# Gated cross-attention with a mixture of experts on 8 cores: a reordered front, key rows placed by a maximum over one element, one context load issued later

## The chip, the cores and the metric

The kernel runs on the 8 cores of one Trainium2 chip. Each core computes 4 of the 32 batches and exchanges nothing with the others. The time is device microseconds of the slowest core. A core has TensorE (PE; PEld is its weight load), VectorE (DVE), ScalarE (ACT), GpSimd (POOL) and SyncE (SP), each with an instruction stream of its own, and 16 DMA engines that serve the queues into which SP and ACT issue transfers. Semaphores tie the streams together.

## The reference, cut to what matters

```python
x = x + tanh(g_xattn) * xattn(layernorm(x), ctx, ctx)   # x (32, 56, 128), ctx (32, 1500, 96)
x = x + tanh(g_ffn) * moe(layernorm(x))                  # 8 experts, hidden 512, the top 2 weighted

def xattn(query, key, value):       # 16 heads of 8
    q, k, v = query @ Wq + bq, key @ Wk + bk, value @ Wv + bv
    return softmax(q k^T / sqrt(8)) v @ Wo + bo
def moe(x):                         # top-2 gates, renormalised
    h = gelu(x @ W1 + b1); return sum_e g_e * (h_e @ W2_e + b2_e)
```

## The kernel before, in words

**Attention of one batch.** The 1500 keys are 12 tiles of 125, in 3 groups of 4 tiles (500 keys). A *key job* projects one group (L1058, or L1064 to L1067 in three passes for batches 2 and 3), a *value job* projects one group of values in four matmuls per pass (L1098). A softmax needs the row maximum first: a *max job* multiplies 128 (head, query) rows with 500 keys (L1087), and VectorE reduces the result (L797). Seven row blocks and three groups make the maxima of a batch. For batch 0 the first four row blocks come as six jobs of two banks each. The negated maxima are transposed (L810, L815) and laid as one more row under the queries in `q_quad` by four small instructions: on VectorE in batch 0 (`place_row`, L822), on ScalarE in the others (L667).

**Units.** The real scores come in 24 *units* per batch (L1133, two matmuls): units 0 to 11 are the 12 key tiles for the first eight heads, units 12 to 23 the same tiles for the other eight. Their left operand is `keys`, where each quad of heads has the high part of the keys, the low part and the high part again, one above the other. These rows are copied from `key_h` and `key_l` by SP's DMAs (L444): for batch 0 there are six of 62.5 KB for each of the three groups (quads 0 and 1, units 0 to 11), and then six of 187.5 KB for quads 2 and 3 (units 12 to 23). So unit 4 waits for the second six, unit 8 for the third six and unit 12 for the six large ones. Each group of six waits until GpSimd has written `key_l` (L559). Batches 1 to 3 have twelve large copies each. ScalarE takes exp of each unit (L740); up to three units may be scored ahead of it. Six units at a time are multiplied with the values (*weigh*, L1148). The units are followed by the experts' two layers (L1220, L1236).

**Order.** Everything is in one order written by hand. `FRONT` lists what stands between the first projections and unit 0. `WORK` has one string for each unit of each batch: what PE issues behind that unit (m max, v value, k key, w weigh, c round a context part for the three-pass keys, r row, h hidden layer, g gates and others). All engines follow the same order in their own streams.

**The front.** `x` is normalised (L778 to L787, with GpSimd's power at L499), transposed (L1248), copied by ScalarE (L658), projected (L1254) and spread into the masked `q_h` (L992 on VectorE for the first eight heads, L508 on GpSimd for the rest). Before it PE runs `WARM` matmuls on zeros (L1242).

**The context.** `ctxT` has two buffers. Batch 2's context (562.5 KB) goes into batch 0's buffer: ScalarE issues that load (L731) behind the last value job of batch 0. It is first read by the c job of batch 2 (L676).

## Time and profile before

| | us |
|---|---|
| median of 3 runs (133.11 to 134.4) | 134.2 |
| the profiled execution | 132.51 |
| span of its slowest core (core 2) | 130.7 |
| spans of the 8 cores | 128.5 to 130.7 |
| unit 0 starts (core 0) | 18.78 |
| unit 12 starts (core 0, core 2) | 30.99, 31.52 |
| last group of matmuls starts (core 0, core 2) | 119.37, 119.88 |

The profile's page is of core 2. Starts are from the span's start of the core named. The granted clock of TensorE is 0.994 to 1.000 on every core. "Idle before" in a row is time in which the engine stood still ahead of the instruction, with the one that ended it.

### The profile page before, as it was taken

The numbers are of one execution on the slowest core, as the hardware profiler recorded it, in microseconds if no ns is written. First come the engines' busy times: TensorE is split into PE (matmuls) and PEld (weight loads), VectorE is DVE, ScalarE is ACT, GpSimd is POOL, SyncE is SP. The second block draws the span as 40 slices with busy tenths as digits, with TensorE's granted clock in tenths as the row PEclk, the third lists the DMA queues.
The fourth block names the chain that finished last, engine by engine and source line by source line (L and its number), as shares of the span: only waits on it lengthen the run. The fifth ranks groups of instructions, "written<-read, shape, count | busy, mean of one in ns | idle before, by whom it ended". The sixth has DMA issues, their size and how long they took to land.

```text
span 130.7 us, 3795 instructions; the slowest of 8 cores (128.5 to 130.7 us)
## 1 busy us (share of the span) xinstructions
PE 122.2 (94%) x1480; PEld 107.7 (82%) x1480; DVE 87.6 (67%) x200; ACT 88.1 (67%) x195; POOL 53.4 (41%) x70
## 2 busy tenths in 40 slices
PE   5899977699999999999999999999999899999980
PEld 5757936679788898988889898889999799999980
DVE  5839978299898887865856892595753476585440
ACT  3258587498889789998879779988666931178000
POOL 5449687028999969685294010005000012200000
PEclk9999999999999999999999999999999999999997
DMA  4992459995999579968949995890000000000000
GB/s 95 207 250 49 99 89 246 216 198 118 207 225 189 161 145 193 225 147 197 311 150 196 238 206 109 218 380 15 0 0 5 0 0 3 5 18 0 0 0 23
DMA packets 5632, 16.77 MB, mean 128 GB/s; under 512 B 1327, under 2 KB 2956, under 8 KB 5614
## 3 DMA queue, kind: packets, MB, share of 16 engines
q1 hardware_dynamic: 5214, 15.68, 50.2%
q10 hardware_dynamic: 400, 0.85, 2.6%
q8 instruction: 12, 0.20, 0.6%
q14 instruction: 6, 0.05, 0.1%
HBM read 7.15 MB, written 0.11 MB: 56 GB/s over the span
## 4 chain that ended last, share of the span: by engine, by line
PE 80%; SPq 5%; DMA 5%; DVE 4%; issue 1%; POOL 1%; ACT 1%; POOLq 0%
PE work_ps L1133 17%; PE pv_ps L1148 16%; PE work_ps L1087 12%; PE work_ps L1220 11%; PE work_ps L1236 11%; PE misc_ps L1098 5%; SPq L444 5%; DMA keys<-key_h 5%; DVE keys L980 2%; PE misc_ps L1064 1%; PE misc_ps L1067 1%; PE misc_ps L1065 1%; POOL key_l L559 1%; PE misc_ps L1160 1%; PE pv_ps L1058 1%
## 5 line engine op out<-in xcount | busy, mean ns | idle before, releaser
L797 DVE TENSOR_REDUCE part_max<-work_ps 128x1 f32<-128x500 f32 (+1 forms) x78 | 51.9, 710 | 18.0 <-PE work_ps L1087 17.5
L740 ACT ACTIVATE prob_all<-work_ps 125x448 f32<-125x448 f32 x96 | 46.9, 548 | 10.4 <-PE work_ps L1133 9.5
L1133 PEld LDWEIGHTS work_ps<-q_quad,keys 97*125 97x125 f32 x192 | 30.7, 187 | 8.8 <-issue 3.5
L1133 PE MATMUL work_ps<-q_quad,keys 97*125 97x224 f32 x192 | 35.2, 283 | 2.5 <-DMA keys<-key_h 1.8
L1087 PE MATMUL work_ps<-key_h,q_h 128*128 128x500 f32 x84 | 30.6, 412 | 0.0
L1148 PE MATMUL pv_ps<-prob_all,val_gelu 125*17 125x112 f32 x768 | 21.5, 260 | 0.0
L1148 PEld LDWEIGHTS pv_ps<-prob_all,val_gelu 125*17 125x17 f32 x768 | 17.4, 97 | 2.7 <-issue 0.8
L559 POOL TENSOR_TENSOR key_l<-key_full,key_h 128x500 fp32r<-128x500 f32 x12 | 15.0, 1260 | 8.0 <-ACT key_full L654 7.5
L1220 PE MATMUL work_ps<-x2T,w 128*128 128x112 f32 x128 | 16.4, 275 | 0.0
L1087 PEld LDWEIGHTS work_ps<-key_h,q_h 128*128 128x128 f32 x84 | 14.2, 191 | 2.2 <-issue 1.3
L1220 PEld LDWEIGHTS work_ps<-x2T,w 128*128 128x128 f32 x128 | 15.3, 192 | 0.0
L499 POOL TENSOR_TENSOR rstd<-var_eps,minus_half 112x1 f32<-112x1 f32 x4 | 2.2, 550 | 24.0 <-DVE var_eps L782 24.0
L1098 PE MATMUL misc_ps<-query_w,ctx_gelu 97*125 97x128 f32 x88 | 11.4, 272 | 0.0
L1098 PEld LDWEIGHTS misc_ps<-query_w,ctx_gelu 97*125 97x125 f32 x88 | 10.6, 187 | 0.2
L532 POOL TENSOR_TENSOR lexp<-euler,logit 112x8 f32<-112x8 f32 x2 | 3.3, 1650 | 15.9 <-DVE logit L881 15.9
L931 DVE SCALAR_TENSOR_TENSOR x_out<-work_ps,gates_all,x_out 112x128 f32<-112x128 f32 x16 | 5.6, 350 | 6.2 <-PE work_ps L1236 5.8
L522 POOL TENSOR_TENSOR q_quad<-q_mix,query_w 96x224 fp32r<-96x224 f32 x16 | 8.5, 559 | 1.1 <-ACT q_mix L725 1.1
L569 POOL TENSOR_TENSOR ctx_l<-ctx_gelu,ctx_h 97x500 fp32r<-97x500 f32 x6 | 7.5, 1256 | 2.1 <-ACT ctx_h L676 2.1
L547 POOL TENSOR_TENSOR key_h<-key_full,zero 128x500 fp32r<-128x500 f32 x6 | 6.1, 1018 | 5.5 <-ACT key_full L654 5.5
L681 ACT ACTIVATE val_gelu<-misc_ps 125x512 f32<-125x512 f32 x11 | 6.6, 600 | 2.5 <-PE misc_ps L1098 2.4
L1236 PE MATMUL work_ps<-w,ctx_gelu 128*112 128x128 f32 x64 | 8.0, 274 | 0.1
L667 ACT ACTIVATE q_quad<-max_rows 1x128 fp32r<-1x128 f32 (+1 forms) x24 | 7.0, 294 | 1.0 <-DVE max_rows L815 0.6
(121 smaller groups left out, 141.9 us busy)
## 6 DMA issues: line engine op xcount, KB each, us to landing
keys<-key_h SPq DMA_DIRECT2D x28, 187.5 KB, 4.0
w<-W_dram SPq DMA_DIRECT2D x8, 512.0 KB, 8.3
keys<-key_l SPq DMA_DIRECT2D x14, 187.5 KB, 4.1
ctx_gelu<-ctxT_dram SPq DMA_DIRECT2D x2, 562.5 KB, 6.6
keys<-key_h SPq DMA_DIRECT2D x12, 62.5 KB, 2.9
ctx_gelu<-ctxT_dram SPq DMA_DIRECT2D x3, 187.5 KB, 4.4
ctx_gelu<-ctxT_dram ACTq DMA_DIRECT2D x1, 562.5 KB, 6.5
keys<-key_l SPq DMA_DIRECT2D x6, 62.5 KB, 2.7
```

The lines of the kernel that those rows point to most:

```text
L522: last = nc.gpsimd.tensor_tensor(out=q_quad[b % 2][0:3 * QR, g].rearrange("p (h q) -> p h q", q=NQ), in0=q_mix[:, g:g + 1, tokens].to_broa ...
L559: nc.gpsimd.tensor_tensor(out=key_l[b % 2][:, tiles].rearrange("c t p -> c (t p)"), in0=key_full[:, i % NG], in1=key_h[b % 2][:, tiles].re ...
L569: nc.gpsimd.tensor_tensor(out=ctx_l[:, i % 2], in0=ctxT[b % 2][:, GT * g:GT * g + GT].rearrange("c t p -> c (t p)"), in1=ctx_h[:, i % 2].b ...
L667: last = nc.scalar.activation(row_place(b, n, k), row_block(n, k), ACT.Copy)
L740: nc.scalar.activation(prob_of(u), scores_ps[0:KP, u % SB, 0:HALF], ACT.Exp, scale=SCALE).then_inc(exp_done, 1)
L797: nc.vector.reduce_max(part_max[:, m0:m1, g], max_banks(b, i), AX_X).then_inc(max_reduced, 1)
L1087: last = mm(banks[:, m - m0], q_h[b % 2][:].rearrange("p h q -> p (h q)")[:, m * P:(m + 1) * P], key_h[b % 2][:, GT * g:GT * g + GT], star ...
L1098: last = mm(bank[0:KP, t * D:(t + 1) * D], ctxT[b % 2][:, GT * g + t], wv_rows, start=True, stop=True)
L1133: last = mm(scores_ps[0:KP, u % SB, (g % 2) * QN:(g % 2 + 1) * QN], keys[0:KS, b % 2, g, t], q_quad[b % 2][0:KS, g], start=True, stop=True)
L1148: last = mm(pv_ps[VW * j:VW * j + VC, r * PQ:(r + 1) * PQ], val[b % 2][:, t, J * r + j, :], prob_of(u)[:, j * PQ:(j + 1) * PQ], start=(t = ...
L1220: last = mm(bank[:, sl * TP:(sl + 1) * TP], w1[:, e, sl * P:(sl + 1) * P], x2T[:, t * TP:(t + 1) * TP], start=True, stop=True)
L1236: last = mm(second_bank(k), gelu[t][:, e, sl * TP:(sl + 1) * TP], w2[:, e, sl * D:(sl + 1) * D], start=(sl == 0), stop=(sl == SL - 1))
```

## The change

- PE's first matmuls: group 0 of the keys is projected in two halves (`first_key_half`), the first ahead of the transpose of x's first tile, the second behind it. The warm matmul between them goes, the other six have 192 columns instead of 208.
- `FRONT` is in another order: value job 0 stands ahead of the first max job, key job 1 behind it, select behind max job 4. The six max jobs, three value jobs and five key jobs ahead of unit 0 are the same.
- GpSimd takes the second power (L499) only when VectorE has normalised the first tile, and sets the ones of the value tiles behind the third `key_l`. Half of `q_quad` is announced after two of its four instructions.
- The query weights come as two loads (`wv` apart).
- `place_row` uses `reduce_max` over an axis of one element in place of `tensor_copy`.
- ScalarE issues the load of batch 2's context behind the exp of unit 3 instead of ahead of unit 0.
- `WORK` has another table: in batch 0, 17 max jobs stand ahead of unit 12 instead of 13.

```diff
-    FRONT = [("max", 0, 0), ("query", 1), ("max", 0, 1), ("key", 0, 2), ("max", 0, 2), ("value", 0, 0),
-             ("max", 0, 3), ("select",), ("max", 0, 4), ("value", 0, 1), ("max", 0, 5), ("value", 0, 2),
+    FRONT = [("value", 0, 0), ("max", 0, 0), ("key", 0, 1), ("max", 0, 1), ("query", 1), ("max", 0, 2), ("key", 0, 2),
+             ("max", 0, 3), ("value", 0, 1), ("max", 0, 4), ("select",), ("max", 0, 5), ("value", 0, 2),
              ("key", 1, 0), ("row", 0, 0), ("key", 1, 1)]
-    WARM, WARM_COLS = 6, 208
+    WARM, WARM_COLS = 6, 192
     WORK = [
-        ("mm", "vmm", "m", "", "vmm", "m", "kmm", "", "", "rw", "mmmcc", "v", "m", "m", "cmk", "mmwm", "",
-         "mm", "k", "m", "mrmw", "mm", "", "mk"),
+        ("m", "m", "mvmm", "m", "vm", "m", "", "mkm", "mm", "rc", "wm", "mmvmcm", "", "", "w", "", "mmm", "",
+         "km", "", "mr", "mwc", "mm", "mkm"),
...
-            for t in range(TILES):
-                root(0, t)
+            root(0, 0)
+            pool.wait_ge(ln_done[0], 1)
+            root(0, 1)
...
-            act.dma_start(query_w[:], query_in).then_inc(query_w_loaded, 16)
+            first, end = QUERY_AT["wv"]
+            act.dma_start(query_w[:, 0:first], query_in[:, 0:first]).then_inc(query_w_loaded, 16)
+            act.dma_start(query_w[:, first:end], query_in[:, first:end]).then_inc(wv_loaded, 16)
...
-                if job == ("value", 0, NG - 1):
-                    act.wait_ge(k_projected, NG)
-                    act.dma_start(ctxT[0][0:KD], ctxT_in[2][0:KD].rearrange("c (t p) -> c t p", p=KP)
-                                  ).then_inc(ctx_loaded[0], 16)
...
+                if u == 3:
+                    act.wait_ge(k_projected, NG)
+                    act.wait_ge(val_done, NG)
+                    act.dma_start(ctxT[0][0:KD], ctxT_in[2][0:KD].rearrange("c (t p) -> c t p", p=KP)
+                                  ).then_inc(ctx_loaded[0], 16)
...
-                    last = nc.vector.tensor_copy(row_place(0, n, k), row_block(n, k))
+                    last = nc.vector.reduce_max(row_place(0, n, k),
+                                                row_block(n, k).rearrange("p m (c a) -> p m c a", a=1), AX_X)
...
+            def first_key_half(n):
+                half = slice(n * GT // 2, (n + 1) * GT // 2)
+                if n == 0:
+                    claim(("key", 0, 0))
+                    pe.wait_ge(ctx_part[0], 16)
+                    pe.wait_ge(ctx_ones_loaded, 32)
+                last = mm(bank_of(("key", 0, 0))[:, n * CK // 2:(n + 1) * CK // 2], wk_rows, ctxT[0][:, half],
+                          start=True, stop=True)
+                if n == 1:
+                    last.then_inc(k_projected, 1)
...
             pe.wait_ge(key_w_loaded, 16)
+            first_key_half(0)
             transpose_x(0)
-            keep_warm()
+            first_key_half(1)
             project_queries(0)
-            key_job(0, 0)
             transpose_x(1)
-            key_job(0, 1)
```

PE's stream from its start up to the first max jobs, before: `xn` is the normalised tile that is transposed, `pv_ps<-ctx_gelu,key_w` a key job, the rows of 128x500 with `q_h` are max jobs.

```order
L1242 MATMUL pv_ps<-prob_all 128x208 x6
L1248 MATMUL misc_ps<-key_w,xn 128x112
L1242 MATMUL pv_ps<-prob_all 128x208
L1254 MATMUL work_ps<-xnT,query_w 128x112
L1058 MATMUL pv_ps<-ctx_gelu,key_w 128x500
L1248 MATMUL misc_ps<-key_w,xn 128x112
L1058 MATMUL work_ps<-ctx_gelu,key_w 128x500
L1087 MATMUL work_ps<-key_h,q_h 128x500 x2
```

The same place with the change.

```order
L1258 MATMUL work_ps<-prob_all 128x192 x6
L1081 MATMUL pv_ps<-ctx_gelu,key_w 128x250
L1264 MATMUL misc_ps<-key_w,xn 128x112
L1081 MATMUL pv_ps<-ctx_gelu,key_w 128x250
L1270 MATMUL work_ps<-xnT,query_w 128x112
L1264 MATMUL misc_ps<-key_w,xn 128x112
L1115 MATMUL work_ps<-query_w,ctx_gelu 125x128 x4
L1104 MATMUL work_ps<-key_h,q_h 128x500 x2
```

Key group 0 now ends ahead of the query projection, and a value job takes the place of key group 1 ahead of the first max job.

ScalarE's stream around unit 0, before: `prob_all` is the exp of a unit, `val_gelu` the copy of a value job, the DMA row is the load of batch 2's context.

```order
L681 ACTIVATE val_gelu<-misc_ps 125x32x16
L731 DMA ctx_gelu<-ctxT_dram 96x1500
L646 ACTIVATE key_h<-work_ps 128x500
L654 ACTIVATE key_full<-work_ps 128x500
L646 ACTIVATE key_h<-pv_ps 128x500
L654 ACTIVATE key_full<-pv_ps 128x500
L740 ACTIVATE prob_all<-work_ps 125x448 x2
L744 ACTIVATE gate_tanh<-later 128x2
L681 ACTIVATE val_gelu<-misc_ps 125x32x16
L740 ACTIVATE prob_all<-work_ps 125x448 x3
```

With the change, from unit 0's exp to the second c job (`ctx_h`).

```order
L741 ACTIVATE prob_all<-work_ps 125x448
L746 DMA ctx_gelu<-ctxT_dram 96x1500
L741 ACTIVATE prob_all<-work_ps 125x448
L686 ACTIVATE val_gelu<-misc_ps 125x32x16
L741 ACTIVATE prob_all<-work_ps 125x448 x3
L651 ACTIVATE key_h<-misc_ps 128x500
L659 ACTIVATE key_full<-misc_ps 128x500
L741 ACTIVATE prob_all<-work_ps 125x448 x2
L681 ACTIVATE ctx_h<-ctx_gelu 97x500
L741 ACTIVATE prob_all<-work_ps 125x448 x2
L686 ACTIVATE val_gelu<-misc_ps 125x32x16
L681 ACTIVATE ctx_h<-ctx_gelu 97x500
```

The first row shown here is unit 3's exp; the load stands behind it, and the first instruction that reads the loaded context stands six exps after the load.

PE's stream up to unit 12, before: the last row but one is unit 12.

```order
L1133 MATMUL work_ps<-q_quad,keys 125x224 x6
L1148 MATMUL pv_ps<-prob_all,val_gelu 17x112 x24
L1133 MATMUL work_ps<-q_quad,keys 125x224 x2
L1087 MATMUL work_ps<-key_h,q_h 128x500 x3
L1133 MATMUL work_ps<-q_quad,keys 125x224 x2
L1098 MATMUL misc_ps<-query_w,ctx_gelu 125x128 x4
L1133 MATMUL work_ps<-q_quad,keys 125x224 x2
L1087 MATMUL work_ps<-key_h,q_h 128x500
```

With the change, from units 9 and 10 to the last max job ahead of unit 12.

```order
L1149 MATMUL work_ps<-q_quad,keys 125x224 x4
L1164 MATMUL pv_ps<-prob_all,val_gelu 17x112 x24
L1104 MATMUL work_ps<-key_h,q_h 128x500
L1149 MATMUL work_ps<-q_quad,keys 125x224 x2
L1104 MATMUL work_ps<-key_h,q_h 128x500 x2
L1115 MATMUL misc_ps<-query_w,ctx_gelu 125x128 x4
L1104 MATMUL work_ps<-key_h,q_h 128x500 x2
```

Between the first weigh and unit 12 stand five max jobs instead of three.

## Rows read from the trace of the kernel before

**Rows 1.** The page's chain that ended last, by engine.

```profile
PE 80%; SPq 5%; DMA 5%; DVE 4%; issue 1%; POOL 1%; ACT 1%; POOLq 0%
```

**Rows 2.** Timeline, PE of core 2: units 4, 12. Start, duration, instruction, idle before.

```profile
23.89 0.48 PE L1133 MATMUL work_ps<-q_quad,keys 97*125 97x224 f32 x2 [1.82 <-DMA keys<-key_h]
...
31.52 0.46 PE L1133 MATMUL work_ps<-q_quad,keys 97*125 97x224 f32 x2
```

**Rows 3.** Chain of waits, core 0, 5 to 34 us: start, duration, what.

```profile
9.46 1.26 POOL key_l L559
10.73 0.59 SPq L444
...
26.70 4.25 DMA keys<-key_h
...
30.99 0.48 PE work_ps L1133 x2
31.47 0.23 PE work_ps L1087
```

**Rows 4.** Timeline, PE: unit 12 on core 4, then on core 7.

```profile
31.09 0.48 PE L1133 MATMUL work_ps<-q_quad,keys 97*125 97x224 f32 x2 [1.17 <-DMA keys<-key_h]
...
30.57 0.48 PE L1133 MATMUL work_ps<-q_quad,keys 97*125 97x224 f32 x2 [0.81 <-DMA keys<-key_h]
```

**Rows 5.** Timeline, PE: last group of matmuls on core 0, then on core 2.

```profile
119.37 7.15 PE L1236 MATMUL work_ps<-w,val_gelu 128*112 128x128 f32 x64
...
119.88 7.15 PE L1236 MATMUL work_ps<-w,val_gelu 128*112 128x128 f32 x64
```

**Rows 6.** Timeline, VectorE of core 0: q_h, six double reduces, row placing, first single reduces.

```profile
7.61 0.62 DVE L992 TENSOR_TENSOR q_h<-q_full,query_w 128x448 fp32r<-128x448 f32 x1
9.56 7.20 DVE L797 TENSOR_REDUCE part_max<-work_ps 128x2 f32<-128x1000 f32 x6 [1.33 <-PE work_ps L1087]
...
17.34 1.29 DVE L822 CAST q_quad<-max_rows 1x128 fp32r<-1x128 f32 x4
19.50 1.26 DVE L797 TENSOR_REDUCE part_max<-work_ps 128x1 f32<-128x500 f32 x2 [0.87 <-PE work_ps L1087]
```

**Rows 7.** Timeline, core 0: first key_h on ScalarE, then first max job on PE.

```profile
8.09 0.59 ACT L646 ACTIVATE key_h<-pv_ps 128x500 fp32r<-128x500 f32 x1 [1.42 <-PE pv_ps L1058]
...
8.82 0.70 PE L1087 MATMUL work_ps<-key_h,q_h 128*128 128x500 f32 x2
```

**Rows 8.** Row placing (min/median/max ns); reduces of 500 and 12 elements (busy, mean ns).

```profile
L822 DVE CAST q_quad<-max_rows x8: 220/245/581, 17.5 to 30.0; 1x128 fp32r<-1x128 f32 x4, 1x96 fp32r<-1x96 f32 x4
...
L797 DVE TENSOR_REDUCE part_max<-work_ps 128x1 f32<-128x500 f32 x72 | 44.9, 669 | 16.5 <-PE work_ps L1087 16.2
...
L810 DVE TENSOR_REDUCE neg_max<-part_max 128x4 f32<-128x12 f32 x4 | 0.7, 168 | 0.1
```

**Rows 9.** Core 2, by source line: two key copies and the context load, us to landing.

```profile
L444 SPq DMA_DIRECT2D keys<-key_l x1: 592/592/592, 15.3 to 15.3; - x1
...
DMA to landing us min/median/max: 2.0/2.0/2.0
...
L444 SPq DMA_DIRECT2D keys<-key_h x1: 590/590/590, 17.9 to 17.9; - x1
...
DMA to landing us min/median/max: 6.0/6.0/6.0
...
L731 ACTq DMA_DIRECT2D ctx_gelu<-ctxT_dram x1: 371/371/371, 16.6 to 16.6; - x1
...
DMA to landing us min/median/max: 6.5/6.5/6.5
```

**Rows 10.** Windows, core 0: busy PE, PEld, DVE, ACT, POOL; PEclk, DMA share, GB/s.

```profile
26.00:27.00 1.00, 1.00 (x12) 0.85 (x14) 0.85 (x3) 1.00 (x3) 0.00 (x0) 1.00 1.00 192
```

**Rows 11.** Timeline, ScalarE of core 0: exps of units 2, 3; first two c jobs.

```profile
21.48 0.99 ACT L740 ACTIVATE prob_all<-work_ps 125x448 f32<-125x448 f32 x2
...
29.18 1.12 ACT L676 ACTIVATE ctx_h<-ctx_gelu 97x500 fp32r<-97x500 f32 x2
```

More of the change, by code:

```diff
@@ L85, in gated_xattn_moe @@
     MAX_JOBS += [[(m, m + 1, g) for g in range(NG) for m in range(MH)] + SECOND_MAX] * (B - 1)
-    FRONT = [("max", 0, 0), ("query", 1), ("max", 0, 1), ("key", 0, 2), ("max", 0, 2), ("value", 0, 0),
-             ("max", 0, 3), ("select",), ("max", 0, 4), ("value", 0, 1), ("max", 0, 5), ("value", 0, 2),
+    FRONT = [("value", 0, 0), ("max", 0, 0), ("key", 0, 1), ("max", 0, 1), ("query", 1), ("max", 0, 2), ("key", 0, 2),
+             ("max", 0, 3), ("value", 0, 1), ("max", 0, 4), ("select",), ("max", 0, 5), ("value", 0, 2),
              ("key", 1, 0), ("row", 0, 0), ("key", 1, 1)]
     KEYS_BY_ACT = 2
-    FRONT_BANKS = {("key", 0, 0): "pv", ("key", 0, 1): "second", ("key", 0, 2): "pv", ("value", 0, 1): "pv",
-                   ("key", 1, 0): "first", ("key", 1, 1): "pv"}
-    WARM, WARM_COLS = 6, 208
+    FRONT_BANKS = {("key", 0, 0): "pv", ("value", 0, 0): "second", ("key", 0, 1): "pv", ("key", 0, 2): "second",
+                   ("value", 0, 1): "pv", ("key", 1, 0): "first", ("key", 1, 1): "pv"}
+    WARM, WARM_COLS = 6, 192
     WORK = [
-        ("mm", "vmm", "m", "", "vmm", "m", "kmm", "", "", "rw", "mmmcc", "v", "m", "m", "cmk", "mmwm", "",
-         "mm", "k", "m", "mrmw", "mm", "", "mk"),
-        ("mm", "", "mw", "m", "m", "vm", "mmc", "vcm", "m", "rm", "wm", "mm", "k", "", "cmm", "vmwr", "m",
-         "m", "km", "", "m", "w", "m", "mm"),
-        ("", "km", "", "mw", "", "mm", "a", "wr", "dmm", "m", "", "v", "mm", "m", "pw", "my", "", "mm", "vm",
-         "", "r", "w", "", "vm"),
-        ("m", "m", "w", "m", "m", "t", "m", "m", "rw", "", "lh", "hg", "", "w", "g", "gh", "gg", "h", "h", "",
-         "w", "s", "h", "bh")]
+        ("m", "m", "mvmm", "m", "vm", "m", "", "mkm", "mm", "rc", "wm", "mmvmcm", "", "", "w", "", "mmm", "",
+         "km", "", "mr", "mwc", "mm", "mkm"),
+        ("", "m", "km", "mrwm", "m", "mcvm", "mm", "wmmm", "", "km", "", "", "mmcvmrm", "", "cwm", "mvmm",
+         "m", "", "kmm", "", "", "rw", "m", "mm"),
+        ("km", "", "w", "mm", "", "vm", "", "", "w", "a", "m", "m", "dm", "w", "p", "m", "mm", "", "vm", "",
+         "r", "wm", "", "vym"),
+        ("", "m", "tm", "wl", "", "mmm", "", "w", "ghr", "", "h", "h", "", "g", "w", "", "gh", "hg", "h", "",
+         "g", "w", "s", "hb")]
     GW = SL * TP
@@ L215, in gated_xattn_moe @@
         query_w_loaded = sem("query_w_loaded")
+        wv_loaded = sem("wv_loaded")
         later_loaded = sem("later_loaded")
@@ L326, in jobs_after @@
             return steps[units[u][0], u % STEPS]
-        order = [("key", 0, 0), ("key", 0, 1)] + FRONT
+        order = [("key", 0, 0)] + FRONT
         for u in range(len(units)):
@@ L521, in spread_quads @@
                 for g in range(QUADS):
-                    last = nc.gpsimd.tensor_tensor(
+                    half = nc.gpsimd.tensor_tensor(
                         out=q_quad[b % 2][0:3 * QR, g].rearrange("p (h q) -> p h q", q=NQ),
@@ L526, in spread_quads @@
                         op=ALU.mult)
-                last.then_inc(q_quad_ready, 1)
+                    if g % 2:
+                        half.then_inc(q_quad_ready, 1)
             def gate_exponentials(t):
@@ L593, in _ @@
             split_low(0, 2)
+            value_ones(0)
+            value_ones(1)
             spread_quads(0)
@@ L713, in _ @@
             key_job(0, 0)
-            key_job(0, 1)
-            act.wait_ge(q_projected, 2)
-            nc.scalar.activation(q_full[:, TP:TOK], query_bank(1), ACT.Identity, bias=bq_c
-                                 ).then_inc(q_copied[1], 1)
-            for t in range(TILES):
-                act.wait_ge(q_copied[t], 1)
-            nc.scalar.activation(q_round[:], q_full[:], ACT.Copy).then_inc(q_rounded, 1)
-            for job in FRONT:
+            for job in FRONT:
+                if job == ("query", 1):
+                    act.wait_ge(q_projected, 2)
+                    nc.scalar.activation(q_full[:, TP:TOK], query_bank(1), ACT.Identity, bias=bq_c
+                                         ).then_inc(q_copied[1], 1)
+                    for t in range(TILES):
+                        act.wait_ge(q_copied[t], 1)
+                    nc.scalar.activation(q_round[:], q_full[:], ACT.Copy).then_inc(q_rounded, 1)
                 if job == ("select",):
@@ L1093, in value_job @@
                 if (b, g) == (0, 0):
-                    pe.wait_ge(query_w_loaded, 16)
+                    pe.wait_ge(wv_loaded, 16)
                 if b >= 2 and g == 0:
@@ L1105, in select_quads @@
                 pe.wait_ge(q_split, 1)
-                pe.wait_ge(*read_of(("key", 0, 1)))
+                pe.wait_ge(*read_of(("key", 0, 2)))
                 for g in range(QUADS):
@@ L1241, in keep_warm @@
             def keep_warm():
-                mm(pv_ps[:, 0:WARM_COLS], warm[:, 0:P], warm[:, 0:WARM_COLS], start=True, stop=True)
+                mm(max_ps[:, MB - 1, 0:WARM_COLS], warm[:, 0:P], warm[:, 0:WARM_COLS], start=True, stop=True)
             def transpose_x(t):
```

8 lines of the change are left out of this document (1 added, 7 removed).

## The prediction

> **What bounds the kernel now.** I read the chain that ended last first: four fifths of it is PE, and the rest is almost all in front of the units [rows 1]. So I looked for the last place where PE stands still. On core 2, the slowest, unit 4 waits 1.82 us for key rows [rows 2]. That is not the general case. On core 0 the chain runs differently: the first `key_l` ends at 10.72, then come 24 copies issued one behind the other by SP, the last at 26.70, its landing 4.25 us later, and then unit 12 at 30.99 [rows 3]. Cores 4 and 7 wait at unit 12 as well, 1.17 and 0.81 us [rows 4]. So the copies of the key rows for the second eight heads set the start of unit 12; what is won ahead of it is lost again there. Behind unit 12 the time is fixed: from there to the last group of matmuls it is 88.4 us on core 0 and 88.4 us on core 2 [rows 2, 3, 5]. PE is the bound from unit 12 on. The gain of the change is therefore (a) how much earlier unit 12 starts, plus (b) what PE has done more by then.
>
> **The change, part by part** (times of core 0).
>
> *Start of the max jobs.* The first max job starts at 8.82, after `key_h` ends at 8.68; `q_h` ends at 8.23 [rows 6, 7]. With the two halves of key group 0 around the transpose, `key_h` ends before `q_h`, which then decides: 8.82 - 8.23 = 0.6, less about 0.1 between an end and a start: 0.5 us earlier. The other end is 0: if the first half has to wait for its context, it holds the transpose up, and `q_h` comes later by as much. The delayed power and the moved memsets touch VectorE's normalisation only; I count them at nothing here (they may give 0.2 on some cores), since `q_h` has POOL's share in it already. The value job ahead of the first max job fits while VectorE makes `q_h`; key job 1 is needed only for the third max job, two reduces (2.4 us) later.
>
> *The six double reduces* are back to back, 7.20 us or 1.2 us each [rows 6], and remain so: the same key and value jobs stand between the max jobs, only in another order, and at most one between two. I allow 0.1 us for one that comes late.
>
> *Row placing.* Four casts take 1.29 us, because the first takes 581 ns and the others 220 [rows 8]. A maximum over one element has 128 elements. Between 168 ns for 12 and 669 ns for 500 elements [rows 8] that is 0.29 us by a straight line: 4 x 0.29 = 1.15 us. The lower end is 4 x 0.17 = 0.7, the upper is 4 x 0.58 = 2.3 us if each waits as the first cast did. I take 1.15, since the cast's wait is of one instruction only. The Trainium skill ("VectorE: DVE Perf Modes", the perf-mode tier table) has reductions at one element a cycle where fp32 copies may go at two, and ("SBUF — State Buffer", Who interferes with whom) has copies in a two-port mode locked against GpSimd. By the first rule alone the new form is dearer; the trace's 581 against 220 ns agrees with the second. Unit 0 moves by 0.5 + 0.14 - 0.1, about 0.5 us, from 18.78 to 18.2. The half announcement of `q_quad` covers select's later place.
>
> *SP's chain.* `key_l` needs `key_full` of group 0, which now ends about 0.6 us earlier, but GpSimd has spread its half of the heads first, so I take 0.45 (ends 0.2 and 0.7): SP starts at 10.3 instead of 10.73. Its first issues are 0.63 us apart; 23 of them are 14.5 us, yet it took 15.97 us to the last [rows 3], so 1.5 us were lost to slow issues while the DMA engines were full. The context load was in flight then: a copy issued at 15.3 landed in 2.0 us, one at 17.9 in 6.0 us, and the load of 562.5 KB itself took 6.5 us [rows 9]. It now comes after unit 3's exp, which ended at 22.47 and will end near 21.5 [rows 11]. So units 4 and 8 find their keys. That takes away core 2's wait of 1.82 us. What is late next is unit 12, whose six copies of 187.5 KB are issued from about 21.7 to 25.5, exactly while the context now loads. The engines moved 192 GB/s at full share there [rows 10]: the copies, 1.125 MB, need 5.9 us, the context at most 2.9 us more. Without the context in between they would land 14.5 us after 10.3 plus 4.25, at 29.1; with all of it in between, at 32.0. I take 30.1, under the middle, because SP starts them with empty engines.
>
> *VectorE before unit 12.* 17 max jobs instead of 13 stand ahead of unit 12; the last needs the 14th reduce done (three banks). First single reduce 19.50 - 0.5 = 19.0, 14 x 0.63 = 8.8, the second row placing 4 x 0.245 = 1.0, and 0.8 as an estimate for the three small instructions between (the negation takes 0.17 [rows 8]): 29.6, and a matmul of 0.23 behind it: 29.8. So even with the keys there unit 12 starts no earlier than about 29.8 [rows 6]. The two bounds are 0.3 us apart.
>
> *Sum.* (a) 30.99 - 30.1 = 0.9; (b) 4 x 0.23 = 0.92 [rows 3]: 1.8 us on core 0. On core 2 (a) is 31.52 - 30.2 = 1.3, with (b) 2.2 us. The slowest core sets the time: 2.0 us.
>
> *Moved work that I cost at nothing.* The c jobs of batch 2 stand at units 9 and 11; ScalarE reaches the first near 26, the context lands near 21.5 + 6.5 = 28. ScalarE then stands about 2 us, while PE works on up to unit 12 and needs the exp of unit 10 only for unit 13, near 30.4; 28 + 0.56 + 0.5 = 29.1 [rows 11]. The cover is 1.3 us; a landing later than 29.3 costs one for one. Batch 1's copies stay behind SP's queue: six large ones after the 30.1 at 192 GB/s end at 36, unit 24 comes near 39. The split of the query weights adds one ACT issue ahead of idle time. The rest of `WORK` moves work under a busy PE: nothing.
>
> **The numbers.** The profiled execution took 132.51, with a span of 130.7; the median of the runs is 134.2, so the profile is 1.7 below it. 132.5 - 2.0 = 130.5 on the profile's footing, and 134.2 - 2.0 = 132.2 on the median's.
>
> **Rivals.**
> 1. *The context takes its share of the key copies.* For it: full engines at 26 us [rows 10], and 2.0 against 6.0 us [rows 9]. Against it: 62.5 KB copies were overtaken there, with fewer bytes queued. Keys at 31.0: (a) is 0, (b) 0.9: 133.3. The Trainium skill ("DMA: Bandwidth & Descriptors", Queues, rings and completion order) has each DMA engine take turns between the queues packet by packet; by that rule the context would be done first and the keys bear its whole time. Chance 0.24.
> 2. *Front and keys both early.* Keys at 29.1, and VectorE's bound of 29.8 earlier by another 0.5 (row placing at its lower end): unit 12 at 29.3; (a) 1.7 + (b) 0.9 = 2.6, and core 2 up to 3.1: 131.4. Chance 0.12.
> 3. *Slower: ScalarE stands at the c job for too long.* The load is now queued beside the large copies, and behind c stand exps 10 and 11 and a value copy. It decides from the point where exp 10 ends after unit 13's old start plus (b), 31.7 + 0.9 = 32.6 [rows 3]: a landing at 31.5, 10 us after the issue, against 6.5 seen. At 12 us unit 13 starts at 33.5 + 1.1 = 34.6: 2.0 slower, 136.2. Chance 0.08.
> 4. *The change doesn't deliver.* The first half waits for its context, the reduces starve, or batches 1 and 2 pay back in waits of ScalarE for what is ahead: 134.2. Chance 0.06.
> The forecast has 0.50.
>
> **Chances.** About 1%, 1.3 us, is what a measurement can tell from no change. Faster: nine tenths of the forecast's 0.50, rival 2 and a little of rival 1: 0.60. Slower: rival 3: 0.08. The rest, 0.32, is the same. The range runs from 130.8 (rival 2 with core 2's share) to 134.4 (rival 4), leaving out rival 3 and the tails.
>
> **What would show it.** Right: `key_l` of group 0 ends near 10.3; unit 0 at 18.2; no wait at unit 4; four placing instructions of about 290 ns without a long first; unit 12 at 30.1 with a wait for `keys` or for a reduce; 88.4 - 0.9 = 87.5 us from unit 12 to the last group. Wrong: unit 12 after 31 (rival 1); `ctx_h` waiting for its load and unit 13 behind it (rival 3); new waits after unit 12 (rival 4).

## The result: 2.3% slower

| | before | changed |
|---|---|---|
| median, us (5 runs each, one chip) | 133.96 | 136.19 |
| ratio | | 1.023, 95% interval 1.018 to 1.029 |
| same kernel measured once more (job with the last experiments) | 132.91 | 136.34; 1.025, 1.020 to 1.030 |

The forecast was 132.2 us (130.8 to 134.4). The time is outside the range, on the other side. The profiled execution of the changed kernel took 138.37 us, an execution in which cores 0 to 3 ran longer than the others; such executions count in the medians, but not in the ratios and mean spans. I read it together with the second profile of the same kernel (136.34 us), and build on what both show.

Cores of that second profile: span and mean granted clock of TensorE. Before, every core had 0.994 to 1.000.

```profile
core 0: 131.1 us, clock 0.987
core 1: 133.6 us, clock 0.987
core 2: 130.9 us, clock 0.987
core 3: 131.5 us, clock 0.986
core 4: 129.9 us, clock 0.999
core 5: 133.9 us, clock 0.975
core 6: 130.6 us, clock 0.987
core 7: 133.7 us, clock 0.974
```

The core that kept its clock (core 4) is in the range of before (128.5 to 130.7), and the three slowest are some 3 us above that range. So there are two losses to find: the forecast gain of 2 us, which is missing on core 4 as well, and one that goes with the clock.

**First loss: keys.** Timeline of PE on core 2 of the changed kernel: start, duration, instruction, idle before it. The rows are unit 4, the last max job ahead of unit 8, unit 8 and unit 12.

```profile
21.97 0.38 PE L1149 MATMUL work_ps<-q_quad,keys 97*125 97x224 f32 x2
...
24.86 0.79 PE L1104 MATMUL work_ps<-key_h,q_h 128*128 128x500 f32 x1
27.07 0.48 PE L1149 MATMUL work_ps<-q_quad,keys 97*125 97x224 f32 x2 [1.43 <-DMA keys<-key_h]
...
32.30 0.81 PE L1149 MATMUL work_ps<-q_quad,keys 97*125 97x224 f32 x6
```

Unit 4 found its keys, at 21.97 instead of 23.89 with a wait of 1.82 [rows 2]. On this core the stall is now one group later, at unit 8, and unit 12 starts at 32.30 instead of 31.52. The chain of waits of the same core says which transfer it is (start, duration, what).

```profile
20.24 1.37 SPq L445
...
22.29 4.74 DMA keys<-key_h
27.03 0.04 issue
27.07 0.48 PE work_ps L1149 x2
```

The last small copy for units 8 to 11 was issued at 22.29 and landed 4.74 us later. The median of such copies in this kernel is 2.0 us, by the page:

```profile
keys<-key_h SPq DMA_DIRECT2D x12, 62.5 KB, 2.0
```

What else was under way is the context load, 562.5 KB, which ScalarE issued at 22.0 on this core, just ahead of it (the line's own view):

```profile
L746 ACTq DMA_DIRECT2D ctx_gelu<-ctxT_dram x1: 338/338/338, 22.0 to 22.0; - x1
...
DMA to landing us min/median/max: 4.7/4.7/4.7
```

Windows of 1 us on this core: busy share of PE, PEld, DVE, ACT, POOL, then the granted clock, the DMA share and GB/s.

```profile
21.00:22.00 1.00, 1.00 (x9) 0.88 (x8) 0.84 (x2) 0.67 (x2) 1.00 (x2) 1.00 0.19 38
...
23.00:24.00 1.00, 1.00 (x10) 0.92 (x9) 0.85 (x2) 0.74 (x2) 0.00 (x0) 1.00 1.04 174
24.00:25.00 1.00, 1.00 (x8) 0.74 (x6) 1.00 (x3) 1.00 (x3) 0.00 (x0) 1.00 0.99 360
...
26.00:27.00 1.00, 0.00 (x0) 0.00 (x0) 0.43 (x1) 0.51 (x2) 0.35 (x1) 1.00 1.01 218
```

Ahead of the load the engines were nearly empty (0.19, 38 GB/s); with it they are full from 23 on, and PE stands through the whole of 26 to 27. The load was done at 26.7 and the copy issued 0.3 us behind it on the other queue at 27.03, so the small copy did not get past the large load. The DMA view of core 2 shows what the engines carried (queue, packets, MB, share of the 16 engines), in 24 to 25 and then in 26 to 27; q10 carries ScalarE's load, q1 SP's copies.

```profile
q10 hardware_dynamic: 60, 0.36, 99.4%
...
q1 hardware_dynamic: 54, 0.22, 100.7%
```

From 24 to 25 nothing of SP's queue moved. The Trainium skill ("DMA: Bandwidth & Descriptors", Queues, rings and completion order) says that a DMA engine takes turns between its queues, and drains a whole packet of several descriptors from one before it switches. The trace agrees in so far as the engines gave the load a whole stretch, and then SP's queue; turns so short that a copy of 62.5 KB gets past a load of 562.5 KB were not seen.

**The other cores.** Core 2 is one of two cases. The two profiles have 16 cores; SP's last small copy went out either clearly ahead of the load or about with it.

| last small copy issued | cores | it landed after, us | PE stood, us |
|---|---|---|---|
| 0.5 to 1.0 us ahead of the load | 7 | 3.5 to 5.2 | 1.8 to 3.3 at unit 12 (one also 0.7 at unit 8) |
| 0.2 us ahead of it to 1.0 behind | 9 | 4.7 to 7.0 | 1.4 to 3.6 at unit 8 |

On all nine cores of the second row the copy landed 0.3 to 0.6 us behind the load. On the seven of the first row units 8 to 11 have their keys in time on all but one, and it is the six large copies for unit 12 that come late. On all 16 the last of these lands at 31.4 to 36.0.

**Second loss: the clock.** Core 5 of the second profile, windows around unit 8.

```profile
27.00:28.00 1.00, 0.00 (x0) 0.00 (x0) 0.00 (x0) 0.00 (x0) 1.00 (x2) 1.00 0.96 184
28.00:29.00 1.00, 0.02 (x1) 0.02 (x1) 0.00 (x0) 0.00 (x0) 0.72 (x2) 0.78 0.99 222
29.00:30.00 1.00, 1.00 (x4) 0.91 (x5) 0.00 (x0) 0.22 (x1) 0.00 (x0) 0.50 1.05 240
...
34.00:35.00 1.00, 1.00 (x4) 0.91 (x5) 0.45 (x1) 0.06 (x1) 1.00 (x3) 0.50 1.08 252
35.00:36.00 1.00, 1.00 (x7) 0.88 (x7) 0.84 (x3) 0.49 (x1) 0.49 (x1) 0.80 0.98 216
```

PE has stood for 3 us; at the end of the stall the granted clock goes from 1.00 (2.4 GHz) to 0.50 (1.2 GHz), and stays there until past 35, though PE is busy again from 28.98 on. What that costs is read from the same stretch on core 5 and on core 4 of that profile, whose clock stayed up: unit 8, the weigh behind it, unit 12.

```profile
28.98 0.76 PE L1149 MATMUL work_ps<-q_quad,keys 97*125 97x224 f32 x2 [3.32 <-DMA keys<-key_h]
...
31.35 2.44 PE L1164 MATMUL pv_ps<-prob_all,val_gelu 125*17 125x112 f32 x48
...
36.85 0.82 PE L1149 MATMUL work_ps<-q_quad,keys 97*125 97x224 f32 x6
```

```profile
27.59 0.47 PE L1149 MATMUL work_ps<-q_quad,keys 97*125 97x224 f32 x2 [1.95 <-DMA keys<-key_h]
...
28.90 1.34 PE L1164 MATMUL pv_ps<-prob_all,val_gelu 125*17 125x112 f32 x48
...
32.81 0.81 PE L1149 MATMUL work_ps<-q_quad,keys 97*125 97x224 f32 x6
```

The same weigh takes 2.44 instead of 1.34 us, and from unit 8 to unit 12 it is 7.87 us instead of 5.22: 2.65 us for one such stretch of low clock. Of the 13 falls near units 8 and 12 in the two profiles four are as long as this one (6.8 us), nine half as long. The Trainium skill ("TensorE: Matmul & The Clock Gate", HAM oscillation — how this bites in real kernels) describes a kernel in which waits for DMA make the clock fall, so that the work behind each wait starts at the low level. The trace agrees: every fall in the two profiles of the changed kernel, but for those at the end of the span, begins between 0.4 us before and 1.6 us behind the end of a stall at unit 8 or unit 12. Three of the 16 cores kept their clock, with stalls of 1.40, 1.43 and 1.95 us.

**What came as planned.** Last group of matmuls on core 0 and on core 2 of the changed kernel:

```profile
121.44 7.15 PE L1252 MATMUL work_ps<-w,val_gelu 128*112 128x128 f32 x64
...
119.82 7.15 PE L1252 MATMUL work_ps<-w,val_gelu 128*112 128x128 f32 x64
```

From unit 12 (33.93 and 32.30, the latter shown above) that is 87.5 us on both, against 88.4 [rows 2, 3, 5]: the four max jobs done earlier are there.

### The profile page after: what moved, and what is told of

Same layout as the page of the kernel before. It is cut to its first block, busy times and chain, and to the rows that moved or that the text cites. A ratio compares the mean times of both kernels' runs of the same rounds, so it can differ in the third digit from the quotient of the medians.

```text
span 136.3 us, 3798 instructions; the slowest of 8 cores (128.9 to 136.3 us)
## 1 busy us (share of the span) xinstructions
PE 125.2 (92%) x1480; PEld 110.9 (81%) x1480; DVE 86.9 (64%) x200; ACT 88.1 (65%) x195; POOL 53.3 (39%) x70
## 4 chain that ended last, share of the span: by engine, by line
PE 72%; SPq 12%; DMA 9%; issue 2%; POOL 1%; DVE 1%; POOLq 0%
PE work_ps L1149 15%; PE pv_ps L1164 15%; SPq L445 11%; PE work_ps L1236 10%; PE work_ps L1252 10%; PE work_ps L1104 10%; DMA keys<-key_h 6%; PE misc_ps L1115 4%; DMA ctx_gelu<-ctxT_dram 3%; PE pv_ps L1081 1%; PE misc_ps L1069 1%; PE misc_ps L1072 1%; PE misc_ps L1070 1%; POOL key_l L561 1%; PE misc_ps L1176 1%
## 5 line engine op out<-in xcount | busy, mean ns | idle before, releaser
L1149 PEld LDWEIGHTS work_ps<-q_quad,keys 97*125 97x125 f32 x192 | 29.6, 191 | 10.4 <-DMA keys<-key_h 4.6
L1149 PE MATMUL work_ps<-q_quad,keys 97*125 97x224 f32 x192 | 33.5, 285 | 4.3 <-DMA keys<-key_h 3.7
L1104 PE MATMUL work_ps<-key_h,q_h 128*128 128x500 f32 x84 | 32.2, 432 | 0.0
L1164 PE MATMUL pv_ps<-prob_all,val_gelu 125*17 125x112 f32 x768 | 22.2, 265 | 0.0
L1164 PEld LDWEIGHTS pv_ps<-prob_all,val_gelu 125*17 125x17 f32 x768 | 18.0, 99 | 2.1 <-issue 0.2
L1104 PEld LDWEIGHTS work_ps<-key_h,q_h 128*128 128x128 f32 x84 | 15.0, 196 | 2.8 <-issue 1.6
L1236 PEld LDWEIGHTS work_ps<-x2T,w 128*128 128x128 f32 x128 | 15.3, 192 | 0.0
L1115 PE MATMUL misc_ps<-query_w,ctx_gelu 97*125 97x128 f32 x80 | 10.4, 272 | 0.0
L1115 PEld LDWEIGHTS misc_ps<-query_w,ctx_gelu 97*125 97x125 f32 x80 | 10.0, 187 | 0.4
L509 POOL TENSOR_TENSOR q_h<-q_full,query_w 128x448 fp32r<-128x448 f32 x7 | 6.8, 990 | 3.2 <-DVE q_full L994 3.2
L946 DVE TENSOR_TENSOR ctx_gelu<-work_ps,later 128x448 f32<-128x448 f32 x8 | 5.0, 624 | 4.8 <-PE work_ps L1236 4.8
## 6 DMA issues: line engine op xcount, KB each, us to landing
ctx_gelu<-ctxT_dram SPq DMA_DIRECT2D x2, 562.5 KB, 7.7
keys<-key_h SPq DMA_DIRECT2D x12, 62.5 KB, 2.0
ctx_gelu<-ctxT_dram ACTq DMA_DIRECT2D x1, 562.5 KB, 8.3
keys<-key_l SPq DMA_DIRECT2D x6, 62.5 KB, 2.0
```

Of the source, the lines that this page charges most:

```text
L1104: last = mm(banks[:, m - m0], q_h[b % 2][:].rearrange("p h q -> p (h q)")[:, m * P:(m + 1) * P], key_h[b % 2][:, GT * g:GT * g + GT], star ...
L1115: last = mm(bank[0:KP, t * D:(t + 1) * D], ctxT[b % 2][:, GT * g + t], wv_rows, start=True, stop=True)
L1149: last = mm(scores_ps[0:KP, u % SB, (g % 2) * QN:(g % 2 + 1) * QN], keys[0:KS, b % 2, g, t], q_quad[b % 2][0:KS, g], start=True, stop=True)
L1164: last = mm(pv_ps[VW * j:VW * j + VC, r * PQ:(r + 1) * PQ], val[b % 2][:, t, J * r + j, :], prob_of(u)[:, j * PQ:(j + 1) * PQ], start=(t = ...
L1236: last = mm(bank[:, sl * TP:(sl + 1) * TP], w1[:, e, sl * P:(sl + 1) * P], x2T[:, t * TP:(t + 1) * TP], start=True, stop=True)
```

## The experiments

The loss has three candidates: **A**, the late load (keys late, then the clock); **B**, the order table; **C**, the front. All ratios are to the kernel before, run on the same chip in the same job. "Mean span" is over the eight cores of the compared runs; "kept" counts the cores of those runs with a mean granted clock of 0.99 or more.

| kernel | ratio (95%) | mean span, us | kept |
|---|---|---|---|
| before (25 runs of the second job) | 1 | 129.56 | 192 of 200 |
| changed | 1.023 (1.018 to 1.029) | 131.66 | 14 of 32 |
| changed, again | 1.025 (1.020 to 1.030) | 131.68 | 7 of 32 |
| changed, load back (e1) | 0.992 (0.988 to 0.996) | 128.73 | 71 of 72 |
| before, load late (e2) | 1.039 (1.031 to 1.046) | 134.63 | 2 of 32 |
| changed, 4 fillers (e3) | none | 130.54 | 15 of 16 |
| changed, old table (e4) | 1.036 (1.029 to 1.042) | 132.64 | 7 of 24 |
| before, placing alone (e5) | 1.001 (0.997 to 1.005) | 129.75 | 70 of 72 |
| before, front alone (e6) | 1.002 (0.998 to 1.006) | 129.39 | 84 of 88 |
| changed, load in early thirds (e7) | 0.995 (0.991 to 0.999) | 128.32 | 69 of 72 |
| before, load in early thirds (e8) | 1.000 (0.995 to 1.005) | 129.72 | 65 of 80 |
| before, table alone (e9) | 0.998 (0.994 to 1.002) | 128.99 | 64 of 64 |
| changed, 6 fillers (e11) | 1.010 (1.005 to 1.016) | 130.68 | 23 of 24 |
| changed, a third of the load late (e12) | 0.989 (0.984 to 0.993) | 128.32 | 40 of 40 |

**e1, the load back at its old place.**

```diff
+                if job == ("value", 0, NG - 1):
+                    act.wait_ge(k_projected, NG)
+                    act.dma_start(ctxT[0][0:KD], ctxT_in[2][0:KD].rearrange("c (t p) -> c t p", p=KP)
+                                  ).then_inc(ctx_loaded[0], 16)
...
-                if u == 3:
-                    act.wait_ge(k_projected, NG)
-                    act.wait_ge(val_done, NG)
-                    act.dma_start(ctxT[0][0:KD], ctxT_in[2][0:KD].rearrange("c (t p) -> c t p", p=KP)
-                                  ).then_inc(ctx_loaded[0], 16)
```

> The changed kernel, with the load of batch 2's context back at its old place, behind the last value job of batch 0 and ahead of unit 0. Theory A (the late load sits among the key copies; unit 8's and unit 12's keys come late for it, PE stands still, and its granted clock falls to half for 3.4 or 6.8 us right behind that stall): unit 8 waits under 0.5 us instead of 1.4 to 3.7, unit 12 starts on core 2 before 31.5 instead of 32.3, the clock falls on few cores or none, and the time is 132 to 133.5 us, at or below the kernel before (134.0). Theory B (the order table, with weigh put off and more max jobs early, leaves PE idle): the stall at unit 8 goes, but fallen clocks stay and the time stays at 135 to 136.5. Theory C (the front brings the key copies into a worse place by itself): unit 8 still waits over 1 us, 135 or more.

Measured: 132.1 us, 0.992, all but one of the cores with full clock. This one edit takes away the whole loss and leaves a gain of 0.8%. On core 2, where unit 4 is latest, the timeline shows units 4, 8 and 12:

```profile
23.77 0.48 PE L1148 MATMUL work_ps<-q_quad,keys 97*125 97x224 f32 x2 [1.60 <-DMA keys<-key_h]
...
27.38 0.38 PE L1148 MATMUL work_ps<-q_quad,keys 97*125 97x224 f32 x2
...
32.43 0.81 PE L1148 MATMUL work_ps<-q_quad,keys 97*125 97x224 f32 x6
```

The wait is back at unit 4 and gone at unit 8. Unit 12 was later than theory A's 31.5, since five max jobs now stand behind unit 8's weigh, and they are given back after unit 12.

**e2, the late load alone.** The edit is the reverse of e1's, on the kernel before.

> The kernel before, with one edit: the load of batch 2's context is issued behind the exp of unit 3, as in the changed kernel. Theory A: unit 4's wait (1.8 us on core 2) goes, a stall of 1.5 to 3 us at unit 8 or unit 12 comes in its place, the granted clock halves behind it on most cores, and the time is 135 to 137 us. Theories B and C (order table or front are the cause): the time is 133.5 to 134.5 or lower, and the clock stays at full speed.

Measured: 138.63 us, 1.039, above the expected 137. Theory A stands: the late load brings the loss with the old table and the old front, so neither of them is needed for it. Here the last small copy went out 0.5 to 0.8 us ahead of the load on every core; four cores stand at unit 8 all the same (1.2 to 2.3 us), and seven at unit 12, for up to 4.7 us, longer than expected. The windows of core 1 show the longer form of the stall, at unit 12, and the unit's row behind it.

```profile
31.00:32.00 1.00, 0.00 (x0) 0.00 (x0) 0.00 (x0) 0.00 (x0) 1.00 (x3) 1.00 0.93 216
32.00:33.00 1.00, 0.00 (x0) 0.00 (x0) 0.00 (x0) 0.00 (x0) 1.00 (x2) 0.73 1.12 264
...
33.27 0.76 PE L1134 MATMUL work_ps<-q_quad,keys 97*125 97x224 f32 x2 [3.82 <-DMA keys<-key_h]
```

**e3, four fillers ahead of unit 8's wait.** They write a bank that nobody reads, and wait for nothing that the stall waits for.

```diff
+                if u == 8:
+                    pe.wait_ge(*read_of(("key", 1, 1)))
+                    for i in range(4):
+                        mm(pv_ps[:, 0:192], ident, key_w[:, 0:192], start=True, stop=True)
```

> The changed kernel with four more matmuls of 192 columns (identity times key weights, into a bank that nobody reads) ahead of unit 8's wait for its keys, so that PE does something in the stall. It takes no wait away. If the fallen clock comes from PE's standing still there (theory A's second half), fewer cores show a clock under 0.99, unit 8 starts when it did, and the slowest core ends 1.5 to 3.4 us earlier: 133 to 134.7 us. Four matmuls cover some 0.5 to 1 us of a stall of 1.4 to 3.7, so the longest stalls may still bring it: a partial effect, 135, would then fit. If the clock falls for another reason, the time is that of the changed kernel, 136.2, or up to 0.5 more.

Measured: 136.33 us; only two of its four executions enter the comparison (134.54 and 135.37), so there is no ratio. In those, 15 of 16 cores kept their clock. Core 0, the fillers and unit 8:

```profile
25.78 1.46 PE L1137 MATMUL pv_ps<-key_w 128*128 128x192 f32 x8
27.68 0.48 PE L1153 MATMUL work_ps<-q_quad,keys 97*125 97x224 f32 x2 [0.44 <-DMA keys<-key_h]
```

Unit 8 starts no earlier than on core 0 of the changed kernel (27.44), but its row takes 0.48 us, not 0.76: the clock stayed up. By its time alone this run is inconclusive; e11 repeats it with more work.

**e4, the changed kernel with the table of before.**

```diff
-        ("m", "m", "mvmm", "m", "vm", "m", "", "mkm", "mm", "rc", "wm", "mmvmcm", "", "", "w", "", "mmm", "",
-         "km", "", "mr", "mwc", "mm", "mkm"),
+        ("mm", "vmm", "m", "", "vmm", "m", "kmm", "", "", "rw", "mmmcc", "v", "m", "m", "cmk", "mmwm", "",
+         "mm", "k", "m", "mrmw", "mm", "", "mk"),
...
```

> The changed kernel with the order table WORK of the kernel before; the late context load, the front and the row placing stay as changed. Theory A: the stall at unit 8 stays (1.5 us or more) and with it most of the loss: 135 to 136.5 us. Theory B (the table costs the time): 133 to 134 us with few fallen clocks. The 0.9 us of max jobs done earlier should be seen between unit 12 and the last group: 88.4 us here on a core whose clock did not fall behind unit 12, against 87.2 with the changed table on cores 2 and 7.

Measured: 137.63 us, 1.036. B falls: with the late load the old table is worse than the new one by 1.3% (1.036 against 1.023). The gain behind unit 12 is there as expected: on core 5, whose clock stayed at 1.000, unit 12 starts at 31.49 and the last group of matmuls at 119.87, 88.4 us, against 87.5 on cores 2 and 7 of the changed kernel (the expectation has 87.2 for these, which is misread).

**e5, the placing alone.**

```diff
-                    last = nc.vector.tensor_copy(row_place(0, n, k), row_block(n, k))
+                    last = nc.vector.reduce_max(row_place(0, n, k),
+                                                row_block(n, k).rearrange("p m (c a) -> p m c a", a=1), AX_X)
```

> The kernel before with the placing instruction alone changed: a maximum over one element in place of the copy, batch 0's row blocks. The prediction's step: 4 x 0.29 us in place of 1.29, so 0.14 us per row job, under what a time can show: 133.0 us, within 0.5. In the trace four instructions of 0.27 to 0.31 us and no long first. If the new form were the cost (a reduction at one element a cycle), 8 x 0.1 = 0.8 us slower.

Measured: 1.001 (0.997 to 1.005), no difference. In the changed kernel's timeline of VectorE, core 2, the four instructions of the first row job take

```profile
17.46 1.16 DVE L828 TENSOR_REDUCE q_quad<-max_rows 1x128 fp32r<-1x128 f32 x4
```

against the estimate of 1.15, and 1.29 before [rows 6]. In this run's own trace the eight instructions take 245 to 281 ns: no long first.

**e6, the front alone, e9, the table alone.** e6 is e1 with e4's edit; e9 is the kernel before with e4's edit the other way round.

> The kernel before with the changed front (order of FRONT, the two key halves, the later power and ones, two query loads, the placing), and the old order table and the old place of the context load. If the front wins its part: unit 0 at 18.2 to 18.5 and 0.3 to 0.5 us faster, 132.6. If it is the front that brings the late cores (unit 0 at 20.3 on one core of the changed kernel, 18.8 on the kernel before): some cores with unit 0 after 20, and a slowest core of 133.5 or more.

> The kernel before with the changed order table alone; load, front and placing as before. The prediction's term (b), four max jobs more ahead of unit 12: 87.5 us instead of 88.4 from unit 12 to the last group, and as much as unit 12 does not start later by it, so 132.1 to 133.0 us. With the load back but all else changed, the time was 0.992 of before; if the table is the whole of that, 0.992 here as well, and the front alone 1.000.

Measured: 1.002 (0.998 to 1.006) and 0.998 (0.994 to 1.002), neither told apart from 1 by the time of the slowest core. The mean spans are 0.2 and 0.6 us under before's 129.56. e1 is 1.0 us under the 129.71 of its own job, which suggests, across jobs and without an interval, that the table brings the larger part of what e1 won. C falls as the cause of the loss, as e1 and e6 have the changed front and lose nothing. A start of unit 0 behind 20 us, seen on core 3 of the changed kernel (20.34), is another matter: it was there on core 2 with the placing alone (20.89), on the front of before, and on no core with the changed front alone (18.09 to 19.23). But over all profiles it is on 10 of the 72 cores with the changed front and on 1 of the 40 with the old one. Whether the front makes it more frequent is open.

**e10 and e11: the changed kernel again, and with six fillers** (`range(6)` in e3's edit).

> The changed kernel itself once more, as the base of the next two: 1.023 of the kernel before within 0.008. Most cores with a granted clock of 0.974 or 0.987, since the clock falls for 3.4 or 6.8 us behind the stall at unit 8.

> The changed kernel with six filler matmuls ahead of unit 8's wait instead of four; nothing waits less. With four, PE's clock stayed up on 15 of 16 cores of the comparison's runs, but not in all runs, and unit 8 began no earlier. If PE's standing still brings the fall, six cover 1.7 us of the stall and the clock falls on still fewer cores: 1.010 to 1.016 of before, that is about 1 us under the changed kernel, with the delay of the keys (unit 8 on cores at 26.5 to 28) as what remains. If the fillers only put work in the way, 1.023 or more.

Measured: 1.025 (1.020 to 1.030) and 1.010 (1.005 to 1.016). The intervals do not meet. Six matmuls whose result nobody reads made the kernel 1.5 us faster, kept the clock on 23 of 24 cores against 7 of 32, and took the mean span from 131.68 to 130.68. The one core of the 24 has its fall at 8.6 us, ahead of all units. So PE's standing still at units 8 and 12 is what brings the low clock there: in this profile unit 12 waits on one core only, for 0.33 us, as the fillers hold PE back at unit 8 on every core. That the remaining 1% is the keys' own delay is argued, not shown; on cores that would not have waited at unit 8 the fillers are in the way.

**e7, the changed kernel with the load in three early thirds.** The added part is shown; the load behind unit 3 goes, and the c job and the value jobs of batch 2 wait for all three.

```diff
+                if job[0] == "value" and job[1] == 0:
+                    g = job[2]
+                    act.wait_ge(k_projected, g + 1)
+                    act.dma_start(ctxT[0][0:KD, GT * g:GT * g + GT],
+                                  ctxT_in[2][0:KD, g * CK:(g + 1) * CK].rearrange("c (t p) -> c t p", p=KP)
+                                  ).then_inc(ctx_loaded[0], 16)
```

> The changed kernel, with the context load neither late nor in one piece: three loads of 187.5 KB, each issued behind the value job of batch 0 that frees its part, so all are under way before unit 0 and the first two well before the second six key copies. If what delays unit 4's keys (1.6 us on core 2 with the load back in one piece) is 562.5 KB queued just then: unit 4's wait under 0.8 us, no stall at unit 8, clock at full speed, and 131.5 to 132.1 us, 0.2 to 0.6 faster than with the load back in one piece (0.992 of before, so 0.988 to 0.991). If the loads slow the first key copies instead, or three issues on ScalarE (about 0.4 us each) hold the key copies ahead of unit 0: unit 0 0.4 to 0.8 later, 0.995 or more.

Measured: 131.87 us, 0.995 (0.991 to 0.999); no stall at unit 4 (21.54 on core 0) nor at unit 8 on any core, and a mean span of 128.32, 0.4 under e1's. By time it can't be told from e1.

**e12, two thirds early, one third behind unit 3.** The diff is against e7.

```diff
-                if job[0] == "value" and job[1] == 0:
+                if job[0] == "value" and job[1] == 0 and job[2] < 2:
...
+                if u == 3:
+                    act.wait_ge(k_projected, NG)
+                    act.wait_ge(val_done, NG)
+                    act.dma_start(ctxT[0][0:KD, 2 * GT:3 * GT],
+                                  ctxT_in[2][0:KD, 2 * CK:3 * CK].rearrange("c (t p) -> c t p", p=KP)
+                                  ).then_inc(ctx_loaded[0], 16)
```

> The changed kernel with the context load in thirds: two of them behind the value jobs ahead of unit 0, the last (187.5 KB) behind the exp of unit 3, where the changed kernel issues all 562.5 KB. If the bytes beside the copies set the delay: a third of it, so unit 8 waits 0 to 0.8 us (changed kernel 1.4 to 3.7), few cores lose clock, 0.996 to 1.003 of before. If any load at that place does it, whatever its size (an order in the queues), over 1.0 us of wait at unit 8 and 1.01 or more.

Measured: 131.21 us, 0.989 (0.984 to 0.993), the lowest ratio of the study, and below the 0.996 to 1.003 that was expected. The load at the same place, with a third of the bytes, brings no stall at unit 8 on any core, and 0.2 to 0.55 us at unit 12 on five; no core loses its clock. On core 2 units 4, 8 and 12 start without a wait.

```profile
22.08 0.38 PE L1156 MATMUL work_ps<-q_quad,keys 97*125 97x224 f32 x2
...
25.59 0.38 PE L1156 MATMUL work_ps<-q_quad,keys 97*125 97x224 f32 x2
...
30.71 0.91 PE L1156 MATMUL work_ps<-q_quad,keys 97*125 97x224 f32 x6
```

On five cores the last small copy went out 0.1 to 0.5 us behind the load, as on most of the nine cores of the table above, and landed after 2.65 to 3.13 us instead of 4.7 to 7.0. So it is the bytes beside the key copies that count, not the place in the program. e12 and e7 have the same mean span, and the intervals of e12, e7 and e1 overlap: which of them is best stays open.

**e8, the kernel before with the load in early thirds.** The edit is e7's, on the kernel before.

> The kernel before with one edit: the context load in thirds, each behind its value job ahead of unit 0. It takes the load away from the second six key copies, and unit 4's wait with it (0.6 to 1.8 us on before's cores); but unit 12 waits for the large copies there, and with the old table these land when they did. If unit 4's wait is lost again at unit 12, as the prediction argued: 0.996 to 1.001. If it is kept: 0.990 to 0.993.

Measured: 1.000 (0.995 to 1.005). Unit 4's wait goes (21.72 on core 2, from 23.89), and unit 12 waits instead, on every core. Core 2:

```profile
31.08 0.48 PE L1135 MATMUL work_ps<-q_quad,keys 97*125 97x224 f32 x2 [1.56 <-DMA keys<-key_h]
```

This is the first argument of the prediction, shown alone: with the old table what is won ahead of unit 12 is lost there. On this core the clock fell once behind that wait (mean 0.987, no other fall among the units of this profile).

## Why the prediction was wrong, step by step

In short: it took the copies of the key rows to land as if the load cost them little, and a stall to cost only its own length.

- *Unit 4's keys, and unit 12 as the place that decides*: right. The wait at unit 4 went in the changed kernel, and e8 shows it lost again at unit 12 where nothing else changes.
- *Units 4 and 8 find their keys*: **the step that failed**, together with the 30.1 for unit 12's keys. The prediction has the third six copies ahead of the context load, from SP starting at 10.3 and 0.63 us per issue, and takes the slow issues, 1.5 us in all, to go away with the load. They did not: from SP's first issue to the 24th it is 15.8 to 17.2 us in the first profile, and still 15.3 to 16.0 in e7, whose loads were issued before unit 0, instead of 14.5. On core 2 SP started at 10.75, and its 15th and 16th issues took 2.00 us together instead of 1.22, so the last small copy went out at 22.29, 0.3 us behind the load at 22.00, and landed 4.74 us later instead of 2.0. So unit 8 stood for 1.4 to 3.6 us on nine of 16 cores. The rows for it were there: 6.0 us to landing for a small copy beside the same load [rows 9]. I used them to say what the move takes away at unit 4, and not what it brings to the copies that come next. An SP on time would not have saved the forecast: on the seven cores where these copies were ahead the loss came at unit 12, and in e2, where they were ahead on every core, seven of eight stood there.
- *Unit 12 at 30.1*: missed, 31.8 to 36.9 over the two profiles. The large copies were to land between 29.1 and 32.0; the last of them landed at 31.4 to 36.0. With the load cut to a third, e12 has unit 12 at 30.03 to 31.53, so the rest of this sum was near. Its bound by VectorE is somewhat short: it takes 0.63 us for a reduce, where the rows have 0.669 [rows 8], 0.5 us more over 14.
- *A stall costs its own length*: an assumption that I did not state, and wrong here. Among the units the kernel before had stalls of at most 1.82 us on any core and no fall of the clock in its profile; behind the stalls of the changed kernel, up to 3.6 us, the clock was halved for a stretch on 13 of 16 cores, worth 2.65 us on core 5. That is the part of the loss that carried the time past the range, and e11 took 1.5 of the 2.5% back by removing it.
- *(b), four more max jobs ahead of unit 12, 0.92 us*: right, 87.5 us from unit 12 to the last group against 88.4. But e9 shows that they are no gain where PE did not wait at unit 12: there they start unit 12 later by about what they save. On core 3 of e9 unit 4 starts at 23.78 and unit 12 at 32.44; on core 2 of before, from 23.89, unit 12 came at 31.52 [rows 2]. For core 2, whose unit 12 did not wait, the prediction counted both this term and the whole earlier start.
- *Row placing, 1.15 us, no long first*: right (1.16).
- *Max jobs and unit 0 half a us earlier, SP at 10.3*: mixed. SP started at 10.8 on average over the cores in the first profile and 10.5 in the second, from 10.9. The mean start of unit 0 over the cores was 18.93 before, 18.86 in the first profile of the changed kernel (with one core at 20.34), 18.49 in the second and 18.67 with the front alone. On core 2 the first key half waited 0.93 us for its context, the case that rival 4 named.
- *ScalarE's c job covered*: held. It waited for the load on three cores of eight, by 0.9, 1.6 and 2.2 us, while PE's waits at units 8 and 12 were for keys. Rival 3 gave 136.2 us, which is what came, but by luck: its mechanism was not at work.
- *Rival 1* had the mechanism, the context taking its share of the key copies, with 133.3 us: at unit 12 and without the clock. On seven of 16 cores the place was right, but the keys came at 31.8 to 36.0, not at 31.0. It should have been worked out for the next group of copies in line as well, not only for the large ones.
- *The chances*: 0.08 for slower was far too low. A load of 562.5 KB moved into the queue of transfers that the kernel waits for twice had no row that bounded its worst case, and that alone should have widened the range upwards. The range's lower end does not follow from the sums either: rival 2 with core 2's 3.1 us gives 131.1, not 130.8.

How the 2.9 us of mean span between e1 and the changed kernel divide: cores of the changed kernel that kept their clock have 130.1 to 130.3 us, 1.4 to 1.6 above e1; that is the keys. The rest, about 1.3 to 1.5, is the clock. The division is rough, as the cores that keep their clock also have the shorter stalls.

## What to carry to other kernels

A transfer that is moved off one wait lands on the next: write down every transfer that is issued while it is in flight, the small ones first, and give each the landing time that the trace shows beside such a load. Where a bulk load must go somewhere among small urgent copies, cut it in pieces; here a third of the bytes at the same place brought the lowest ratio. And price a stall of the bounding engine with the slow stretch behind it, not by its length alone.
